# Second cross-attention: a new order of units, and score steps read as 1024 columns over two banks

## What was changed

The units of the key stage are put in another order, with the query unit fifth (the first pair has its own order). Turn, sum, spread and query projection of the key stage are made as two matmuls of 64 output columns, and the turn is a matmul against the identity in place of a transpose. The turn now follows unit 0, the spread unit 1 and the sum unit 3; output scaling (`out_c`) moves behind the fourth subtraction; exponentials come from unit 2 on. The two banks of a score step now lie next to each other, and one maximum and one copy read both (1024 columns); the output accumulator moves from the fourth score bank to the second turn bank. The order in which steps take the banks is another.

```diff
--- before.py
+++ after.py
@@ -41,22 +41,25 @@
 PLACED_BY_ACT = (4, 8, 12)
 NKC = (S2 + S) // P
 NKT = (NKC + 3) // 4
-KEY_UNITS = [(0, 0), (0, 1), (0, 2), (0, 3), (1, 0), (1, 1), (1, 2), (1, 3), None, (0, 4), (1, 4)]
+KEY_UNITS = [(0, 0), (0, 1), (0, 2), (0, 3), None, (1, 0), (1, 1), (1, 2), (1, 3), (0, 4), (1, 4)]
+FIRST_KEY_UNITS = [u for u in KEY_UNITS if u and u[1] < 4] + [None, (0, 4), (1, 4)]
 NKU = len(KEY_UNITS)
+TURN_AT, SPREAD_AT, SUM_AT = 0, 1, 3
+OUT_AT = 3
 NPC = NKU + NKT
 PAIRS = B * H // 2
 NSB = NKC // 2
 NSG = (NSB + 1) // 2
-NSC = 2 * NSG
-RUN = NSC + 1
+NSC = NSG
+RUN = NSC + 2
 NACC = NSB
 CHUNK = 3
-STEP_BANKS = ((0, 1), (2, 3), (4, 5), (0, 1), (2, 3), (4, 5), (4, 5), (0, 1), (2, 3))
-LEFT_BY_SCORES = 2 * 6 + 2
-
-AT_KEYS = {4: (0,), 5: (1,), 6: (2,), 7: (3,), 8: (4,), 9: (5,), 10: (6,)}
-AT_VALUES = {3: (0,), 4: (1,), 5: (2,), 6: (3,), 7: (4,), 8: (5, 6)}
-AT_SCORED = {0: (7,), 2: (8,)}
+STEP_BANKS = (0, 1, 2, 0, 2, 1, 2, 0, 1)
+LEFT_BY_SCORES = 6 + 1
+
+AT_KEYS = {n: (n - 2,) for n in range(2, 9)}
+AT_VALUES = {n: (n - 2,) for n in range(2, 9)}
+AT_SCORED = {2: (7,), 4: (8,)}
 SCL = 64 ** -0.25
 ONE = 1
 MG_NEG = 15
@@ -111,7 +114,7 @@
         WIDE1, (S2_, OP) = banks("score_bank1")
         SP_ = [S0, S1, S2_]
         TP = banks("turn_bank")[1]
-        PJ = banks("proj_bank")[1]
+        WIDE2, PJ = banks("proj_bank")
 
 
         XN = OA[:, 0:4, :]
@@ -143,14 +146,15 @@
 
         def bank_left_at(n):
             return max(m for m in range(n - EXP_STEPS, n) if EXP_BANK[m % EXP_STEPS] == EXP_BANK[n])
-        SC = [SP_[0], SP_[1], SP_[2], TP[1], PJ[0], PJ[1]]
-
-        def score_bank(n):
-            return SC[STEP_BANKS[n // 2][n % 2]]
+        WC = [w[:, :].rearrange("p (j k) -> p j k", j=2) for w in (WIDE0, WIDE1, WIDE2)]
+        OPC = TP[1]
+
+        def score_banks(s_):
+            return WC[STEP_BANKS[s_]][:, :, 0:2 * S if s_ < NSG - 1 else S]
 
         def left_by_step(s_):
             before = [m for m in range(s_ - NSG, s_) if STEP_BANKS[m % NSG] == STEP_BANKS[s_]]
-            return 2 * max(before) + 2
+            return max(before) + 1
         ON, OC, recA = [RS[:, c:c + 512].rearrange("p (j k) -> p j k", j=DC) for c in (14336, 14848, 15360)]
 
         ctile = RX[:, 0:4096].rearrange("p (s t d) -> p s t d", s=4, t=4)
@@ -173,7 +177,8 @@
         woC = [PT[:, :, :].rearrange("p a b -> p (a b)").rearrange("p (h n) -> p h n", n=D),
                RV[:, 4352:6400].rearrange("p (h n) -> p h n", n=D)]
         acc = RV[:, 6400:7424].rearrange("p (u k) -> p u k", u=2)
-        run_max = RK[:, 6912:7424]
+        run_max = WA[:, 0:2, :, :].rearrange("p a c d -> p (a c d)")
+        fold_max = RK[:, 6912:7424]
         half_max = RK[:, 7424:7680]
         diag = RK[:, 7680:7936]
         recip = RK[:, 7936:8192]
@@ -903,9 +908,9 @@
                 act.wait_ge(pjc_mm, p * NPC + e0 + n + 1)
                 act.activation(dst, PJ[(e0 + n) % 2][:, 0:src], ACT.Copy, **kw).then_inc(pjc_out, 1)
 
-            def key_taken(p, n):
-
-                if KEY_UNITS[n] is None:
+            def key_taken(p, n, units=KEY_UNITS):
+
+                if units[n] is None:
                     act.wait_ge(pjc_mm, p * NPC + n + 1)
                     act.activation(QD, PJ[n % 2][:, 0:S], ACT.Copy, scale=SCL)
                     for j in range(2):
@@ -913,21 +918,21 @@
                                              scale=SCL)
                     ins.then_inc(pjc_out, 1)
                     return
-                u, m = KEY_UNITS[n]
+                u, m = units[n]
                 w = 512 if m < 4 else P
                 projected(p, n, 0, keyC[:, u, m * 512:m * 512 + w], w, scale=SCL)
 
             def keys_c(p, g):
 
                 for n in range(NKU):
-                    if n == 2:
+                    if n == TURN_AT + 1:
                         on_diagonal(g)
                     key_taken(p, n)
                     exps_c(g, 1, AT_KEYS.get(n, ()))
 
             def values_c(p, g):
                 for n in range(NKT):
-                    if n == 2:
+                    if n == TURN_AT + 1:
                         on_diagonal(g)
                     w = min(4, NKC - 4 * n)
                     projected(p, NKU, n, valC[:, 4 * n:4 * n + w, :].rearrange("p k d -> p (k d)"), w * P)
@@ -937,10 +942,8 @@
 
                 for n in range(NSC):
                     act.wait_ge(c_run, g * RUN + n + 1 + ONE)
-                    x = scoreC[:, u, 4 * (n // 2) + n % 2:min(4 * (n // 2) + 4, NKC):2, :]
-                    w = 2 * S if n < NSC - 2 else S
-                    act.activation(x, score_bank(n)[:, 0:w].rearrange("p (k q) -> p k q", q=S),
-                                   ACT.Copy).then_inc(c_kept, 1)
+                    x = scoreC[:, u, 4 * n:min(4 * n + 4, NKC), :].rearrange("p (i j) q -> p j i q", j=2)
+                    act.activation(x, score_banks(n).rearrange("p j (i q) -> p j i q", q=S), ACT.Copy).then_inc(c_kept, 1)
                     if before:
                         exps_c(g - 1, 1 - u, AT_SCORED.get(n, ()))
 
@@ -955,7 +958,7 @@
             for n in range(NKU - 3):
                 if n == 2:
                     ln_sqrt(5)
-                key_taken(0, n)
+                key_taken(0, n, FIRST_KEY_UNITS)
             ln_evac(3, C_G2, C_B2)
             act.wait_ge(ln_out, 8)
             for c in range(DC):
@@ -1242,24 +1245,33 @@
                                    skip_group_check=rows_[1] - rows_[0] < P)
                 mm.then_inc(pjc_mm, 1)
 
-            def turn_max(g):
+            def columns(halves):
+                return ((0, 64), (64, P)) if halves else ((0, P),)
+
+            def turn_max(g, halves=False):
 
                 pe.wait_ge(c_run, g * RUN + RUN + ONE)
                 pe.wait_ge(c_sub, g * NSG + ONE)
                 for t in range(QT):
-                    mm = pe.transpose(TP[0][:, t * P:(t + 1) * P], half_max[:, t * P:(t + 1) * P], ident[:, :])
+                    for lo, hi in columns(halves):
+                        mm = pe.matmul(TP[0][lo:hi, t * P:(t + 1) * P], half_max[:, t * P + lo:t * P + hi], ident[:, :],
+                                       start=True, stop=True, skip_group_check=halves)
                 mm.then_inc(c_turned, 1)
 
-            def spread_max(g):
+            def spread_max(g, halves=False):
                 pe.wait_ge(c_diag, g * QT + QT)
-                pe.matmul(TP[0][:, S:2 * S], ones[:, :], diag, start=True, stop=True).then_inc(c_spread, 1)
-
-            def key_unit(p, n):
-
-                if KEY_UNITS[n] is None:
-                    project(p, n, [((0, P), (0, S), wq[:, c, :], latT[:, c, :], c == 0, c == DC - 1) for c in range(DC)])
+                for lo, hi in columns(halves):
+                    mm = pe.matmul(TP[0][lo:hi, S:2 * S], ones[:, lo:hi], diag, start=True, stop=True,
+                                   skip_group_check=halves)
+                mm.then_inc(c_spread, 1)
+
+            def key_unit(p, n, units=KEY_UNITS):
+
+                if units[n] is None:
+                    project(p, n, [((lo, hi), (0, S), wq[:, c, lo:hi], latT[:, c, :], c == 0, c == DC - 1)
+                                   for c in range(DC) for lo, hi in columns(True)])
                     return
-                u, m = KEY_UNITS[n]
+                u, m = units[n]
                 project(p, n, [((64 * j, 64 * j + 64), (0, 512 if m < 4 else P), wk[:, c, 64 * u:64 * u + 64],
                                 xlT[:, c, :].rearrange("p (t j k) -> p j t k", j=2, k=P)[:, j, 4 * m:4 * m + 4, :]
                                 if m < 4 else latT[:, c, j * P:(j + 1) * P], c == 0, c == DC - 1)
@@ -1271,12 +1283,12 @@
                 pe.wait_ge(c_kept, g * NSC + LEFT_BY_SCORES + ONE)
                 for n in range(NKU):
                     key_unit(p, n)
-                    if n == 0:
-                        sum_c(g - 1, 0)
-                    if n == 1:
-                        turn_max(g)
-                    if n == 3:
-                        spread_max(g)
+                    if n == TURN_AT:
+                        turn_max(g, halves=True)
+                    if n == SPREAD_AT:
+                        spread_max(g, halves=True)
+                    if n == SUM_AT:
+                        sum_c(g - 1, 0, halves=True)
 
             def values_p(p, g, first=False):
                 pe.wait_ge(wvc_in, p * 16 + 16)
@@ -1285,12 +1297,12 @@
                     w = min(4, NKC - 4 * n)
                     project(p, NKU + n, [((0, P), (kk * P, (kk + 1) * P), lhs(4 * n + kk, c), wv[:, c, :],
                                           c == 0, c == DC - 1) for kk in range(w) for c in range(DC)])
-                    if n == 0:
-                        if not first:
-                            sum_c(g - 1, 1)
+                    if n == TURN_AT:
                         turn_max(g)
-                    if n == 2:
+                    if n == SPREAD_AT:
                         spread_max(g)
```

(46 more changed lines are left out.)

## The computation

```python
def _L1_xattn_ref(image_embeds, latents, ...):   # (2, 4096, 256), (2, 256, 256)
    x = layer_norm(image_embeds, ln1_g, ln1_b)
    l = layer_norm(latents, ln2_g, ln2_b)
    q = l @ Wq                                   # 16 heads of 64
    kv = jnp.concatenate([x, l], axis=1) @ Wkv   # 4352 keys and values
    k, v = jnp.split(kv, 2, axis=-1)
    ...
    w = jnp.einsum('bhqd,bhkd->bhqk', q * scale, k * scale)
    w = jax.nn.softmax(w.astype(jnp.float32), axis=-1)
    out = jnp.einsum('bhqk,bhkd->bhqd', w, v)
    return out.transpose(0, 2, 1, 3).reshape(B, S_lat, INNER) @ Wo
```

## Where the time went without the edit

| | before |
|---|---|
| time, median of 3 runs | 2224.35 us (2221.13 to 2224.76) |
| the profiled execution's own time | 2222.43 us |
| its span | 2220.6 us |
| TensorE busy | 1974.1 us (89%) |
| VectorE busy | 1493.8 us (67%) |
| ScalarE busy | 1320.9 us (59%) |
| GpSimd busy | 1030.7 us (46%) |
| granted TensorE clock, mean | 0.935 of full speed |

### Profiler output for the unedited kernel

The page is one execution under the profiler, slowest core; times in us unless marked ns, Lnnn a source line. Parts: engine busy times, 40 slices in busy tenths (PEclk is TensorE's granted clock), DMA queues, the critical chain, the costliest instruction groups (busy, mean ns, idle before and its releaser), DMA issues.

```text
span 2220.6 us, 41725 instructions
## 1 busy us (share of the span) xinstructions
PE 1974.1 (89%) x13812; PEld 1265.4 (57%) x13876; DVE 1493.8 (67%) x2277; ACT 1320.9 (59%) x2387; POOL 1030.7 (46%) x966
## 2 busy tenths in 40 slices
PE   6899999899987329899999999999999999987888
PEld 2654445454444214666566765676566765565866
DVE  4577864688968974677676776757677776774513
ACT  2477774477766512676776766756676776762411
POOL 3356664266650000365655756655665755663000
PEclk9999999999997559999999999999999999998659
DMA  8632227644405701000000000200000000002000
GB/s 284 173 62 56 50 92 236 158 93 88 91 2 187 246 0 38 8 9 0 7 7 7 7 0 7 83 8 1 8 7 7 7 7 0 7 0 94 1 0 10
DMA packets 63568, 119.41 MB, mean 54 GB/s; under 512 B 7900, under 2 KB 48111, under 8 KB 57711
## 3 DMA queue, kind: packets, MB, share of 16 engines
q1 hardware_dynamic: 63474, 118.19, 18.8%
HBM read 95.89 MB, written 22.28 MB: 53 GB/s over the span
## 4 chain that ended last, share of the span: by engine, by line
PE 69%; DVE 16%; issue 5%; ACT 4%; DMA 3%; POOL 2%; SPq 0%; ACTq 0%; DVEq 0%; POOLq 0%
PE proj_bank L1241 22%; PE score_bank L1322 7%; DVE RK L1795 6%; PE score_bank L1308 6%; PE proj_bank L1130 5%; PE score_bank L1090 5%; PE turn_bank L1115 4%; PE proj_bank L1308 3%; PE turn_bank L1112 2%; DMA key_parts<-RK 2%; POOL RV L720 1%; PE proj_bank L1115 1%; DVE RS L339 1%; DVE RS L1656 1%; PE score_bank L1422 1%
## 5 line engine op out<-in xcount | busy, mean ns | idle before, releaser
L720 POOL TENSOR_TENSOR RV<-RV,RS 128x512 f32<-128x512 f32 x480 | 612.3, 1276 | 60.3 <-ACT RS L900 23.1
L1818 DVE TENSOR_TENSOR RS<-RS,turn_bank 128x1024 f32<-128x1024 f32 (+1 forms) x288 | 311.6, 1156 | 85.2 <-PE turn_bank L1255 85.2
L1570 DVE CUSTOM_DVE_ANT_0 RS<-score_bank,RS 128x1024 bf16<-128x1024 f32 x256 | 307.0, 1216 | 80.8 <-PE score_bank L1090 77.4
L720 POOL TENSOR_TENSOR RV<-RS 128x512 f32<-128x512 f32 x32 | 41.0, 1281 | 600.3 <-ACT RS L900 600.3
L900 ACT ACTIVATE RS<-RS 128x1024 f32<-128x1024 f32 (+1 forms) x288 | 288.7, 1009 | 2.9 <-DVE RS L1818 2.0
L1322 PE MATMUL score_bank<-RS,RV 128*64 128x256 f32 x2176 | 257.7, 386 | 2.5 <-ACT RS L900 2.5
L1241 PE MATMUL proj_bank<-RK,RX 128*128 128x128 f32 x2048 | 238.3, 276 | 0.5 <-issue 0.5
L1241 PEld LDWEIGHTS proj_bank<-RK,RX 128*128 128x128 f32 x2048 | 233.7, 192 | 7.6 <-issue 6.6
L1241 PE MATMUL proj_bank<-RX,RK 128*64 128x512 f32 x1024 | 232.5, 597 | 2.2 <-ACT RK L888 1.3
L1322 PEld LDWEIGHTS score_bank<-RS,RV 128*64 128x64 f32 x2176 | 149.4, 138 | 99.3 <-issue 35.3
L1795 DVE TENSOR_TENSOR RK<-score_bank,RK 128x512 f32<-128x512 f32 (+1 forms) x256 | 168.5, 658 | 49.3 <-PE score_bank L1308 39.2
(11 more groups left out here) (273 smaller groups left out, 3447.4 us busy)
## 6 DMA issues: line engine op xcount, KB each, us to landing
RX<-ctx_dram SPq DMA_DIRECT2D x32, 512.0 KB, 4.8
key_parts<-RK SPq DMA_DIRECT2D x32, 384.0 KB, 3.8
RS<-key_parts SPq DMA_DIRECT2D x32, 384.0 KB, 4.8
RX<-ctxT_dram SPq DMA_DIRECT2D x8, 1024.0 KB, 10.6
RS<-mask_dram SPq DMA_DIRECT2D x8, 1024.0 KB, 7.0
RS<-maskT_dram SPq DMA_DIRECT2D x8, 1024.0 KB, 6.8
RS<-key_parts SPq DMA_DIRECT2D x32, 256.0 KB, 4.8
context_normed<-RX SPq DMA_DIRECT2D x16, 512.0 KB, 3.8
```

What stands on the lines that cost most here:

```text
L720: pool.tensor_tensor(acc[:, u, :], bank_c(u, 0) if n == 1 else acc[:, u, :], bank_c(u, n), ALU.add)\
L1570: dve.tensor_tensor_reduce(unread[:, i % 2, :], [WIDE0, WIDE1][i % 2][:, :], maskb[:, t, c * 1024:(c + 1) * 1024], 1.0, NEG, ALU.add, ALU. ...
L1818: dve.tensor_tensor(x, x, TP[0][:, S:2 * S].unsqueeze(1).broadcast_to(list(x.shape)), ALU.add)\
```

## Forecast, written ahead of the run

TensorE, busy over 95% of the second cross-attention, was taken as the bound, so only its waits and losses count. Scoring 18.6 us plus key stages 22.5, less 3 for the turn, gave 38 us less: 2186 us, range 2166 to 2208.

## Measured

New time over old: 0.9774, so faster.

The changed kernel takes 2172.71 us (median of 4 runs, 2172.33 to 2175.22) against 2224.15 us before; the ratio is 0.9774, 95% interval 0.9757 to 0.9791. That is 51 us less. The profiled execution took 2172.33 us, its span is 2170.5 us.

The account below looks back on a forecast made before the run.

Parts of the forecast that it names:

- In each head's scoring: Seventh score step waits 0.56 us for ScalarE's copy; the new bank order removes it, 0.6 us for each of 31 heads.
- The wide read: Score steps: one 1.22 us maximum for two of 0.69, saving VectorE 0.2 us a step; copy starts only after it.
- no step would wait: Scoring: six bank halves still cover three steps, and no step was found for which TensorE then waits.
- In the key stage: Halves give 1.2 us, less waiting 0.2 to 0.4: 1.5 us a pass, 22.5 us over 15 key stages.
- Matmuls in halves of 64 columns: Key stage: sum, turn, spread and query unit in 64-column halves save about 0.3 us each, 1.2 us.
- The wait for the query unit's copies: Key stage's end: query unit fifth removes the 1.05 us wait, but late ScalarE leaves about 0.85 us in another place.
- the turn of the maximum: Among the values: the turn as a plain matmul costs about 0.2 us, taking 3 us back in all.
- The feared other side: Scoring: later copy makes TensorE wait 2 us a head, costing 64 us against 23 saved, 2265 us; slower given 0.05.

## Looking back

### Why the time fell further than predicted

The prediction was 2186 us, 38 us less than before, in a range of 2166 to 2208; measured were 2172.71 us, 51 less, within the range.

The main cause: TensorE sets the pace of this stage (busy for 868.8 of the 900 us from 1000 to 1900 before, 894.7 after), and the change takes away three losses of its time. In each head's scoring it waited 0.6 to 0.7 us for ScalarE's copy of a score bank; in each key stage it lost about 1.1 us on matmuls over all 128 columns between matmuls over 64, and waited 1.05 us for the copies of the query unit. The wide read, which the change is partly named after, is not one of them. A pass of two heads went from 68.59 to 65.41 us.

**In each head's scoring**, 16.4 to 16.5 us became 15.6 to 15.7, 0.7 to 0.8 us less. The prediction put this at 0.6 us a head and laid it to the bank order alone: the seventh of nine score steps waited 0.56 us for ScalarE's copy of the sixth. The size was near, the reason incomplete, and this is the step that failed. With the bank order alone the kernel before took 2221.65 us beside 2222.54: the wait moved to the fifth step, which now needed the third step's copy, and ScalarE did two exponentials of the head before ahead of it, so that TensorE stood still for 0.40 to 0.69 us there. With the order and those two exponentials moved behind the third and fifth step's copies the kernel before took 2201.57 us beside 2223.36, and its two scorings of a pass 31.41 us, almost the changed kernel's 31.36. The change had moved them too, and the prediction, which said that no step would wait, didn't name it as a condition; that this term came out near its size is luck to that extent. The other way round, the changed kernel with the old order took 2200.84 us in place of 2172.71, waiting 0.69 us a head. Both are needed. (The late exponentials alone, with the old order and narrow reads, were not run.)

**In the key stage**, 1.91 us went in a pass where 1.5 was predicted, in two terms:

- Matmuls in halves of 64 columns. The prediction said 1.2 us. Eight units with turn, spread and sum took 15.91 us before (1072.31 to 1088.22 us in the kernel before) and 15.03 after (15.89 less 0.86 of the query unit between them), 0.88 us; the query unit with the two small ones took 2.30 us without the wait and then 2.06, 0.24 us. Together it is 1.1 us. With the whole array put back, a key stage of the changed kernel took 1.05 us more and the kernel 2192.34 us, 20 more. That leaves under 0.1 us a stage for the other moves there (turn, spread and sum in other places, earlier exponentials), which were not tried alone. This is TensorE's loss where a matmul over all columns stands between matmuls over half of them. The Trainium skill, "TensorEngine Tiling (Array Packing)", Key Properties, says that a change of the tiling mode, unlike a change of tile, drains TensorE; the 0.64 us for a turn in whole-array form against 0.43 in halves agrees.
- The wait for the query unit's copies. The prediction let 0.2 to 0.4 us of 1.05 go and expected ScalarE to end the stage late; 0.79 went, and it was not late. With the query unit ninth again the changed kernel took 2191.69 us, 19 more. That the unit's place takes the wait away was right; the term was too small. The prediction does not write out how it came to 0.85 us. By recorded lengths a copy of 0.60 us and an exponential of 1.05 make 1.65 us for each unit of 1.72, so ScalarE would hardly catch up behind the query unit. Followed directly by one another they take less, as ScalarE's timeline of the changed kernel shows; in brackets its idle time:

```profile
1073.93 0.58 ACT L909 ACTIVATE RK<-proj_bank 128x512 f32<-128x512 f32 x1
1074.40 1.05 ACT L905 ACTIVATE RS<-RS 128x1024 f32<-128x1024 f32 x1
1075.35 0.59 ACT L909 ACTIVATE RK<-proj_bank 128x512 f32<-128x512 f32 x1
1075.83 1.05 ACT L905 ACTIVATE RS<-RS 128x1024 f32<-128x1024 f32 x1
1076.79 0.60 ACT L909 ACTIVATE RK<-proj_bank 128x512 f32<-128x512 f32 x1
...
1078.51 0.60 ACT L909 ACTIVATE RK<-proj_bank 128x512 f32<-128x512 f32 x1 [0.17 <-PE proj_bank L1244]
```

From copy to copy it is 1.42 and 1.44 us, under the 1.72 us of a unit, so ScalarE catches up after the query unit. Before the last of these copies it even stands idle for 0.17 us. The 0.26 us of wait that are left, in place of the 0.85 expected, are for this copy: TensorE is through with the small unit (0.61 us from 1078.29) before the copy ends at 1079.11.

**Among the values** the turn of the maximum, a plain matmul against the identity in place of a transpose, costs 0.23 us a pass, as predicted (0.2).

**The wide read**, one maximum over the two banks of a score step, takes 1.22 us, as predicted, and lies off the path, as predicted. With two reads of 512 columns in its place the changed kernel took 2175.03 us, not measurably more than 2172.71. The feared other side, a wait because the copy starts only after the whole maximum, did not come: from 1000 to 1950 us TensorE waits for no copy in the scoring. Only in the first head's, where nothing is weighed between the steps, did it wait for the copies, 0.72, 1.52 and 1.52 us; the kernel before waited 0.55, 0.46, 0.46 and 3.64 us there.

**The first pass** the prediction had not counted; it placed the stage at 1000 to 2020 us, but its first key unit starts at 864. The first key stage and the first head's scoring took 37.62 us before and 34.17 after, 3.4 less. Not all of that is the change's: from 882 to 901 us the granted clock was 0.82 of full speed before, as a mean, and 1.00 after. The changed kernel with the query unit moved back in the later passes alone, and with narrow reads, took 35.99 and 34.89 us there at a granted clock of 0.82. So 1.6 to 2.7 us are the change's, as far as these runs tell.

The sum: 48.8 us in 15 passes and 3.4 in the first, less 0.8 that the stage began later; predicted were 38 in all. Behind the last head 2.7 us are lost again: the output scaling, now behind the fourth subtraction, must end before TensorE may weigh the last head's values, and it waits 1.2 and 7.0 us where the kernel before waited 3.1 and 2.5. The prediction had no term for this. The spans of the two profiled executions differ by 50.1 us; the 1.4 us that are missing here come behind that point, and their cause stays open.

The two experiments in the key stage (20 and 19 us) and the pair in the scoring (22 us) add up to more than the 51 us. Three reasons can be read from the traces. The turn among the values, 0.23 us in 15 passes, gives 3.4 back. The late query unit waits 1.34 us in the changed kernel, where the kernel before waited 1.05, which is 4.4 over 15 passes. And there are the 2.7 us behind the last head.

### What to carry to other kernels

When a ring of buffers passes through two engines, a new order moves the wait to another step unless the slower engine's other work is moved out of the way of the same copies: look at what stands between the copies, step by step, before counting the wait as gone. Small matmuls slipped in between tiled ones should have the same tiling, if splitting them costs nothing. An instruction widened on an engine that TensorE does not wait for did not change the time here (2175.03 us with narrow reads, 2172.71 with wide ones).

### What the runs showed of the hardware that was not expected

- ScalarE's records overlap when they follow each other without a wait: a copy recorded at 0.60 us and an exponential at 1.05 us take 1.42 to 1.44 us together, so a sum of recorded lengths overstates a busy stretch by about 0.2 us a pair here.
- VectorE's records overlap too: with narrow reads in the changed kernel, maxima of 512 columns, recorded at 0.68 us, follow one another every 0.60 us when each goes to the other half of the running maximum (two in 1.28 us from the first start to the last end, and steps 1.20 us apart). In the kernel before, where each waits for the one just before it, they came 0.72 us apart (1559.31, 1560.04, 1560.74 us). The Trainium skill, "VectorE: DVE Perf Modes", section "The DRAIN you can't avoid", has the next operation start only when the pipeline is empty, and adds: "A next op that is not held starts earlier". The recorded spans overlap by 0.08 us here, which agrees with the second sentence. For a sum of such steps the measured distance between starts decides.
- So a wide read saved VectorE nothing against two independent narrow ones (1.25 us a step against 1.20); against two dependent ones, at twice 0.72 us, it saves 0.2.
